# One of four row-sum units of each chunk moves from VectorE to ScalarE

### What does this kernel compute?

```python
def _lap_mul(A, x):
    d = 1.0 / jnp.sqrt(jnp.sum(A, axis=-1))
    return d[:, None] * (A @ (d[:, None] * x))
z = _lap_mul(A, x) @ W1 + b1
z = jax.nn.leaky_relu(z, negative_slope=0.1)
...
A2 = S + A
out = _lap_mul(A2, x) @ W2 + b2
...
h = jax.nn.relu(jnp.matmul(A, jnp.matmul(x, W1)) + b1)
h = jax.nn.relu(jnp.matmul(A, jnp.matmul(h, W2)) + b2)
```

### What was edited?

The unit in slot 1 of each chunk is no longer summed by VectorE's reduction over 128x4096. ScalarE copies it in four pieces of 128x1024 (one for each block of 128 rows), each with `accum_out`, into a scratch place that overlaps `tmp_a` and `tmp_b`, which are not in use in this stage. The pieces are issued ahead of ScalarE's PSUM copies of sub-steps 7, 8, 9 and 10. The load of slot 1 now waits for the new semaphore instead of VectorE's, and the sum over the four units waits for both.

```diff
+ACT_UNIT = 1
+def summed(c, i):
+
+    return (NU - 1) * c + i + (i < ACT_UNIT)
...
-        tmp_a = sb("tmp_a", [P, CW])
-        tmp_b = sb("tmp_b", [P, CW])
-        tmp_c = sb("tmp_c", [P, CW])
+        tmp = sb("tmp", [P, 3, CW])
...
+        tmp_a, tmp_b, tmp_c = tmp[:, 0, :], tmp[:, 1, :], tmp[:, 2, :]
+        unused = tmp[:, 0:2, :].rearrange("p b n -> p (b n)")
...
+        SUM_AT = 7
...
                         sp.wait_ge(turned, SUBS * c + SPU * (i - 3))
-                        sp.wait_ge(unit_summed, NU * c + (i - 3))
+                        if i == ACT_UNIT:
+                            sp.wait_ge(act_summed, RB * c)
+                        else:
+                            sp.wait_ge(unit_summed, summed(c - 1, i))
...
+            def row_part(c, r):
+
+                if r == 0:
+                    act.wait_ge(unit_in[ACT_UNIT], 16 * (c + 1))
+                if c or r:
+                    act.wait_ge(act_summed, RB * c + r)
+                act_fn(unused, stream[:, ACT_UNIT, r * UB * P:(r + 1) * UB * P], ACT.Copy,
+                       accum_out=part[:, ACT_UNIT, c * RB + r:c * RB + r + 1]).then_inc(act_summed, 1)
...
+                    if 0 <= s - SUM_AT < RB:
+                        row_part(c, s - SUM_AT)
                     turned_now = ps[:, 2 + n % 3 * SB:2 + (n % 3 + 1) * SB, :]
...
-                    if s % SPU == 0:
+                    if s % SPU == 0 and s // SPU != ACT_UNIT:
                         dve.wait_ge(unit_in[s // SPU], 16 * (c + 1))
...
                     if s == SUBS - SPU:
-                        dve.wait_ge(unit_summed, NU * (c + 1))
+                        dve.wait_ge(unit_summed, (NU - 1) * (c + 1))
+                        dve.wait_ge(act_summed, RB * (c + 1))
```

More of the change, by code:

```diff
@@ L241, in build @@
         unit_summed = sem("unit_summed")
+        act_summed = sem("act_summed")
         sums_step = sem("sums_step")
@@ L353, in _ @@
                     sp.wait_ge(turned, SUBS * NC + SPU * (u - 3))
-                    sp.wait_ge(unit_summed, NU * (NC - 1) + u + 1)
+                    if u == ACT_UNIT:
+                        sp.wait_ge(act_summed, RB * NC)
+                    else:
+                        sp.wait_ge(unit_summed, summed(NC - 1, u))
                 else:
```

### What does the profiler show before the change?

The page is one execution under the profiler, slowest core; times in us unless marked ns, Lnnn a source line. Parts: engine busy times, 40 slices in busy tenths (PEclk is TensorE's granted clock), DMA queues, the critical chain, the costliest instruction groups (busy, mean ns, idle before and its releaser), DMA issues.

```text
span 1384.5 us, 17725 instructions
## 1 busy us (share of the span) xinstructions
PE 1225.8 (89%) x6014; PEld 966.9 (70%) x6014; DVE 1158.2 (84%) x1092; ACT 908.2 (66%) x1057; POOL 214.0 (15%) x270
## 2 busy tenths in 40 slices
PE   4686788989997999999995697979899999999997
PEld 4575677777885666666663575757678888888886
DVE  4476788888983999999999586868788888899997
ACT  3454555667774656566564576767787777777875
POOL 0000000000000000111111858485720000000000
PEclk8689999999998999999997898989999999999999
DMA  9999999978760636455456877877759999699993
GB/s 378 418 413 378 354 341 353 356 296 335 280 236 9 235 121 233 146 182 197 142 216 246 317 273 280 304 275 300 277 204 360 377 365 379 242 359 386 394 382 141
DMA packets 72244, 397.44 MB, mean 287 GB/s; under 512 B 6400, under 2 KB 19456, under 8 KB 50176
## 3 DMA queue, kind: packets, MB, share of 16 engines
q1 hardware_dynamic: 53952, 342.24, 65.1%
q10 hardware_dynamic: 14144, 46.14, 8.3%
q0 software_dynamic: 4096, 8.40, 1.8%
HBM read 325.45 MB, written 71.30 MB: 287 GB/s over the span
## 4 chain that ended last, share of the span: by engine, by line
PE 44%; DVE 6%; POOL 6%; issue 6%; ACT 3%; DMA 2%; ACTq 0%; DVEq 0%; POOLq 0%
PE ps L493 9%; PE ps L494 9%; PE ps L498 9%; POOL work L1239 6%; PE ps L599 3%; PE ps L601 3%; PE ps L600 3%; PE ps L602 3%; PE ps L583 3%; DMA work<-scaled_rows,near_idx 2%; DVE top_val L1038 2%; DVE top_idx L1041 2%; ACT work L871 1%; DVE low L979 1%; ACT high L736 1%
## 5 line engine op out<-in xcount | busy, mean ns | idle before, releaser
L979 DVE TENSOR_TENSOR low<-stream,high 128x1024 fp32r<-128x1024 f32 x384 | 455.6, 1219 | 44.9 <-ACT high L736 34.3
L736 ACT ACTIVATE high<-stream 128x1024 fp32r<-128x1024 f32 x384 | 400.3, 1057 | 99.3 <-PE ps L498 87.4
L493 PE MATMUL ps<-high,op_hi 128*128 128x512 f32 x768 | 308.9, 402 | 42.3 <-ACT high L736 42.0
L494 PE MATMUL ps<-high,op_lo 128*128 128x512 f32 x768 | 302.9, 394 | 0.0
L498 PE MATMUL ps<-low,op_hi 128*128 128x512 f32 x768 | 240.2, 394 | 15.3 <-DVE low L979 15.3
L493 PEld LDWEIGHTS ps<-high,op_hi 128*128 128x128 f32 x768 | 146.7, 191 | 75.0 <-ACT high L736 43.2
L803 ACT ACTIVATE stream<-ps 128x1536 f32<-128x1536 f32 (+1 forms) x96 | 125.7, 1311 | 110.7 <-PE ps L602 75.6
L467 PE MATMUL ps<-ident,stream 128*128 128x128 f32 x1024 | 148.0, 301 | 47.4 <-ACT work L712 38.7
L1239 POOL DMA_INDIRECT work<-scaled_rows,near_idx x128 | 172.6, 1349 | 88.0 <-issue 39.6
L498 PEld LDWEIGHTS ps<-low,op_hi 128*128 128x128 f32 x768 | 145.4, 190 | 49.2 <-DVE low L979 18.7
L467 PEld LDWEIGHTS ps<-ident,stream 128*128 128x128 f32 x1024 | 134.1, 157 | 63.0 <-ACT work L712 44.0
(11 more groups left out here) (114 smaller groups left out, 1421.6 us busy)
## 6 DMA issues: line engine op xcount, KB each, us to landing
stream<-adjT SPq DMA_DIRECT2D x104, 2048.0 KB, 7.7
stream<-in_adj SPq DMA_DIRECT2D x32, 2048.0 KB, 15.0
adjT<-work ACTq DMA_DIRECT2D x40, 1024.0 KB, 8.3
stream<-in_adj SPq DMA_DIRECT2D x24, 1024.0 KB, 5.8
adjT<-stream SPq DMA_DIRECT2D x24, 1024.0 KB, 6.6
stream<-adjT SPq DMA_DIRECT2D x4, 1024.0 KB, 7.0
xs<-in_x SPq DMA_DIRECT2D x8, 256.0 KB, 15.0
scaled_rows<-work ACTq DMA_DIRECT2D x4, 512.0 KB, 6.4
```

What stands on the lines that cost most here:

```text
L493: mm(bank(par), op_hi[op][:, cols], a_hi, start=s == 0 and m == 0, stop=False)
L494: mm(bank(par), op_lo[op][:, cols], a_hi, start=False, stop=False)
L736: act_fn(high[:, s % RING, :], stream[:, UNITS[k][s // SPU], (s % SPU) * SW:(s % SPU + 1) * SW], ACT.Copy).then_inc(high_made, 1)
L979: v.tensor_tensor(low[:, s % RING, :], stream[:, UNITS[k][s // SPU], (s % SPU) * SW:(s % SPU + 1) * SW], high_f[:, s % RING, :], ALU.subtr ...
```

### How long did it take before?

| | us |
|---|---|
| time, median of 3 runs (lowest, highest) | 1387.06 (1379.95, 1388.11) |
| the profiled execution's own time | 1386.26 |
| span of the profiled execution | 1384.5 |
| TensorE busy | 1225.8 (89%) |
| VectorE busy | 1158.2 (84%) |
| ScalarE busy | 908.2 (66%) |
| GpSimd busy | 214.0 (15%) |

### What was expected?

Transfers were taken to bound the early chunks and a nearly full TensorE the late units. From 1387 us, minus 2 for VectorE's relief, plus 3 for ScalarE's copies, gave 1388 us, range 1378 to 1400.

### Faster or slower?

The edit saved 0.64% of the run time.

The changed kernel takes 1376.16 us (median of 13 runs, 1374.07 to 1383.71) against 1386.43 us before (median of 13, 1378.95 to 1389.92): ratio 0.9936, with a 95% interval of 0.9919 to 0.9954. The profiled execution took 1376.7 us, its span is 1374.9 us. A second series of the same kernel, on another occasion, gave 1380.93 us against 1385.63 us, ratio 0.9966 [0.9945, 0.9988].

The account below looks back on a forecast made before the run.

Parts of the forecast that it names:

- Transfers pace the early chunks, TensorE the late units: First 330 us: DMA share 1.02 from 20 to 100 us; by 244.80 us TensorE busy 9.37 of 9.50 us.
- The relief is worth 2 us, as TensorE lacks only 0.13 us a unit to be full: First 330 us: 35.3 us less VectorE work gains at most 0.13 us per unit, 2 us with chunk-border waits.
- ScalarE's new work costs 3 us: Four copies a chunk, 34 us in all, hide early; each of the last four chunks loses 0.7 us, 3 us together.
- The later load of slot 1 does no harm: Each chunk's second slot is released about three sub-steps later, but its load has most of a chunk to land.
- Nothing after the first stage moves: The change acts only while adj is turned, about the first 330 us; the sum has no term for later stages.

### Why was the prediction wrong?

The prediction was no change, 1388 us in 1378 to 1400; measured were 1376.16 us against 1386.43 us. Two steps failed. The gain from relieving VectorE was put at 2 us, and it measured 5.8 us in the units where it acts. And nothing behind the first stage was expected to move, while the profiles differ by 7.1 us there.

The main cause of the gain that belongs to the change is VectorE's relief: TensorE no longer waits behind the 4.41 us reduction in slot 1. A unit's length is read from TensorE's first transpose of it to the first transpose of the next (us; chunks are counted from 0, and in the first four the moved loads shift the units against each other):

| | slot 1, chunk 4 | chunk 5 | chunk 6 | chunk 7 | sum of the four | slot 2, chunk 6 | chunk 7 |
|---|---|---|---|---|---|---|---|
| before | 9.4 | 10.9 | 9.4 | 12.1 | 41.9 | 9.5 | 10.9 |
| changed, first profile | 9.0 | 9.0 | 9.0 | 9.0 | 36.1 | 9.8 | 13.4 |
| changed, second profile | 9.0 | 9.0 | 9.0 | 9.0 | 36.1 | 9.7 | 13.4 |
| changed, VectorE's reduction put back | 9.4 | 10.9 | 9.4 | 11.6 | 41.4 | 9.5 | 10.9 |
| before, slot 1 summed by nobody | 9.0 | 9.0 | 9.0 | 9.0 | 36.1 | 9.4 | 10.9 |

Slot 1 gains 5.8 us with the change, and loses nearly all of it when only that reduction comes back. Over all eleven profiles, with gathers and without, the four units take 36.1 us in the five without VectorE's sum and 41.4 to 43.9 us in the six with it. Slot 2, where three of the four copies stand, gives back 2.8 us in the last two chunks (0.3 and 2.5). The rest, 3.0 us, is most of the 3.6 us by which the stage ends earlier. The largest single wait that went is in chunk 7 of the kernel before: `low` is made only after the reduction, and TensorE waits 2.81 us for it. In the changed kernel this wait is gone, and in slot 2 of the same chunk one of 2.48 us stands where one of 1.62 us stood.

```profile
287.78 4.41 DVE L946 TENSOR_REDUCE part<-stream 128x4 f32<-128x4096 f32 x1
...
293.38 0.73 PE L438 MATMUL ps<-low,op_hi 128*128 128x512 f32 x2 [2.81 <-DVE low L959]
```

Whole times agree, less sharply. With the reduction put back the ratio to the kernel before was 0.9982 [0.9962, 1.0002], against 0.9936 and 0.9966 for the change in its two series; with the neighbour gathers left out the same edit cost 4.7 us (0.9757 to 0.9791, intervals apart). What the 10.3 us between the medians hold beyond some 4 us came, as far as the profiles show, with the gather pass. It took 281.6 us in the one profiled execution and 288.2 us in a second one of the same changed kernel; timed again, the changed kernel was 4.7 us faster (1380.93 against 1385.63 us), not 10.3 us, and that time lies inside the predicted range.

- *Transfers pace the early chunks, TensorE the late units.* For the early chunks this held as far as seen: TensorE began the fifth chunk at 161.2 us before and at 160.7 us after. For the late units it did not: the unit in slot 1 of chunk 6 went from 9.44 to 9.03 us.
- *The relief is worth 2 us, as TensorE lacks only 0.13 us a unit to be full.* This step failed. Busy for 9.37 of 9.50 us was taken as a floor, but without the reduction the same unit took 9.03 us, and those of chunks 5 and 7 fell by 1.9 and 3.1 us. Over the first 330 us TensorE waited 9.0 us for VectorE's `low` before and 5.2 us after, and 9.8 us with the reduction put back; without gathers this wait was 7.5 us with the change and 7.8 us with the reduction put back, so the sum of the waits shows it less surely than the units. The Trainium skill says, in "Perfetto Trace Analysis", section "Optimizing Scalar/DVE Operations", that offloading work to ScalarE may make sense where VectorE is saturated. The trace agrees: where VectorE was busy for 9.50 of 9.50 us the unit became 0.4 us shorter.
- *ScalarE's new work costs 3 us.* In size this held: slot 2 of the last two chunks became 2.8 us longer. That the copies do it is argued from two rows: without VectorE's sum and without copies (slot 1 summed by nobody) slot 2 kept its 9.4 and 10.9 us. The copy's price held too (1.054 us measured, 1.06 us forecast); the accumulator's reading, 0.188 us each and 6.0 us in all, had no number in the sum. Most of the new work went into ScalarE's waits, which fell by 33.1 us ahead of the evictions. With the reduction put back, so that only the copies and the later load remain, slot 2 of these two chunks took no longer than before, and the whole kernel was 1.8 us slower than before with the gathers left out and 2.5 us faster with them; neither differs clearly from zero.
- *The later load of slot 1 does no harm.* It did none, but it was given no gain. A milder delay of that load alone made the kernel before faster, ratio 0.996 [0.9942, 0.9979], about 5.5 us; it was already ahead by 7.2 us at the start of the fifth chunk (154.0 us against 161.2 us before). The changed kernel was there at 160.7 us in the first profile and 160.1 us in the second: it kept about 1 us of this at most.
- *Nothing after the first stage moves.* The sum had no term for the gather pass, and this step put the time out of the range. Before and changed kernel reach the last `MAX8`, the end of the neighbour search, 2.5 us apart, and the end of the gather pass behind it 9.6 us apart. Without these 7.1 us the time would have been in the range; how much of them was luck of the executions is open, as said below.

A hint of how the pass comes to differ lies in TensorE's clock. At the pass's start TensorE stands idle for 12.90 us before, 12.88 us in the first profile after, and 12.74 us in the second, and then works at a granted clock of 0.50, the 1.2 GHz level. Windows of 2 us from there (PEclk is the third number from the end), before:

```profile
794.20:796.20 2.00, 2.00 (x5) 1.61 (x6) 2.00 (x3) 2.00 (x3) 1.70 (x2) 0.50 0.26 66
...
798.20:800.20 2.00, 2.00 (x7) 1.71 (x7) 1.83 (x2) 0.60 (x1) 1.69 (x2) 0.50 0.28 66
800.20:802.20 2.00, 2.00 (x10) 1.61 (x10) 0.16 (x1) 1.06 (x1) 1.70 (x2) 0.99 0.97 336
```

The changed kernel, first profile:

```profile
791.70:793.70 2.00, 2.00 (x5) 1.61 (x6) 2.00 (x3) 2.00 (x3) 1.69 (x2) 0.50 0.23 66
793.70:795.70 2.00, 2.00 (x11) 1.81 (x10) 2.00 (x3) 1.82 (x2) 1.70 (x2) 0.56 0.04 10
795.70:797.70 2.00, 2.00 (x12) 1.66 (x11) 1.86 (x2) 0.93 (x3) 1.70 (x2) 1.00 0.30 80
```

The changed kernel, second profile:

```profile
788.90:790.90 2.00, 1.97 (x5) 1.59 (x6) 2.00 (x3) 2.00 (x3) 1.64 (x2) 0.50 0.23 66
790.90:792.90 2.00, 2.00 (x9) 1.81 (x8) 2.00 (x3) 1.82 (x2) 1.70 (x2) 0.50 0.05 8
792.90:794.90 2.00, 2.00 (x9) 1.71 (x8) 1.88 (x2) 0.64 (x2) 1.70 (x2) 0.59 0.32 82
794.90:796.90 2.00, 2.00 (x12) 1.66 (x11) 0.32 (x1) 1.10 (x2) 1.70 (x2) 1.00 0.92 336
```

Before, the clock is back at 1.00, the 2.4 GHz level, after about 6 us; in the first profile after, within 4 us; in the second, during the sixth microsecond. From there, in the first profile after, the pass and the gathers that wait for it run about 1 us earlier than before, counted from the first gather, and the pass settles in the other pattern. In the kernel before with the scratch arrays merged and in the one with the later load alone, the clock also came back after 5.5 us or more, and their passes took 288.2 and 288.3 us. With slot 1 summed by nobody, and with VectorE's reduction put back, it came back within 4 us, and the passes took 290.5 and 286.1 us. So all four late returns go with 288.2 to 288.7 us, and the early ones scatter. The Trainium skill, "TensorE: Matmul & The Clock Gate", section "What's actually happening", says that the gate's window is free-running and doesn't reset when the kernel starts; two executions of one kernel with different returns agree with that. That the clock's return sets the pattern is argued from these seven profiles; no run fixed it. Open, too, is whether the change makes the even pattern likelier. Of its 25 times 15 lie under 1379 us, 10 of 13 in the first series and 5 of 12 in the second; of the 73 times of the kernel before 17 lie under 1383 us, the same mark moved by the 4 us of the first stage. That points to a likelier even pattern, but only two of the 25 executions were profiled, so it is not shown.

### What carries over to other kernels?

Do not take an engine's busy time as the floor of a stretch: TensorE showed 9.37 of 9.50 us and the unit still fell to 9.03 us. Measure the units from start to start, in the kernel as it is and with the work in question left out, and look for single waits of the fullest engine behind the operation that is to be moved. Work put on an engine that waits for transfers is mostly absorbed (39.7 us of new work on ScalarE gave back 2.8 us here), but count its small companions, such as the reading of an accumulator. Before a gain under 1% is explained, place it between fixed points of both traces and profile the same kernel twice: a stage that the change does not touch can supply most of a single difference.

### What did the runs show of the hardware?

- A pass of the same instructions took 281.6 us in one execution and 288.2 us in another of the same kernel, with even steps of 30.9 us or alternating ones of 28.2 and 37 us. The last stage, from the eighth norm to the end, took 355.8 to 355.9 us in all of the profiles.
- After an idle time of 12.4 to 13.3 us TensorE stayed at the 1.2 GHz level (granted clock 0.50) for between about 3 and 6 us in seven executions of almost the same code.
- A unit in which TensorE showed busy for 9.37 of 9.50 us took 9.44 us from start to start, and 9.03 us once a 4.41 us reduction on VectorE was gone from it.
- ScalarE's accumulated copy is two instructions in the trace: 1.054 us for 128x1024 float32 from SBUF and 0.188 us to read the accumulator out.
- Delaying a load that is not needed soon, and nothing else, made the kernel about 5.5 us faster (ratio 0.996 [0.9942, 0.9979]) in a stage whose DMA share is near 1.
